# Reordering the work around the last query chain of a one-core transformer block, with the second layer norm applied by VectorE

**Profile.** The page is one execution under the profiler, slowest core; times in us unless marked ns, Lnnn a source line. Parts: engine busy times, 40 slices in busy tenths (PEclk is TensorE's granted clock), DMA queues, the critical chain, the costliest instruction groups (busy, mean ns, idle before and its releaser), DMA issues.

```text
span 130.0 us, 2546 instructions
## 1 busy us (share of the span) xinstructions
PE 122.2 (94%) x966; PEld 106.7 (82%) x966; DVE 101.4 (78%) x243; ACT 72.5 (56%) x112; POOL 53.5 (41%) x80
## 2 busy tenths in 40 slices
PE   6979999999999997699989999999999999999991
PEld 6956888888788895588865888888899899999991
DVE  0058989798979799698959849998899959995621
ACT  3000477996999360676347899988665465640000
POOL 1006020018429612168425599069976890110000
PEclk9999999999999999999999999999999999999999
DMA  4899991020000300000000000000001101112112
GB/s 146 293 388 401 415 402 52 0 64 20 0 0 0 86 3 5 0 0 5 0 0 0 0 3 8 0 0 0 5 0 40 40 8 38 40 40 81 66 60 81
DMA packets 4620, 9.06 MB, mean 70 GB/s; under 512 B 640, under 2 KB 2688, under 8 KB 4352
## 3 DMA queue, kind: packets, MB, share of 16 engines
q1 hardware_dynamic: 4608, 8.90, 19.4%
HBM read 6.80 MB, written 1.57 MB: 64 GB/s over the span
## 4 chain that ended last, share of the span: by engine, by line
PE 59%; DVE 21%; DMA 6%; issue 4%; ACT 3%; POOL 2%; SPq 2%; POOLq 0%; DVEq 0%
PE psum L433 18%; PE psum L559 9%; PE psum L560 9%; PE psum L439 8%; DMA embed<-embed_in 6%; DVE bn_stats L1003 5%; PE psum L588 4%; PE psum L475 3%; POOL bn_rstd L887 2%; PE psum L460 2%; DVE up_sign L1019 2%; DVE down_sign L1025 2%; DVE attT_lo L1050 2%; PE psum L448 2%; ACT act_qkv L740 2%
## 5 line engine op out<-in xcount | busy, mean ns | idle before, releaser
L433 PE MATMUL psum<-down_sign,gT_hi 128*128 128x256 f32 x96 | 23.6, 286 | 0.0
L433 PE MATMUL psum<-down_sign,gT_lo 128*128 128x256 f32 x96 | 23.3, 283 | 0.0
L559 PE MATMUL psum<-up_sign,x2T_hi 128*128 128x512 f32 x48 | 19.8, 412 | 0.0
L772 ACT ACTIVATE gT_hi<-psum,columns 128x512 fp32r<-128x512 f32 x24 | 15.1, 690 | 8.1 <-PE psum L439 8.1
L560 PE MATMUL psum<-up_sign,x2T_low 128*128 128x512 f32 x48 | 18.9, 393 | 0.0
L433 PEld LDWEIGHTS psum<-down_sign,gT_lo 128*128 128x128 f32 x96 | 18.4, 191 | 0.1
L433 PEld LDWEIGHTS psum<-down_sign,gT_hi 128*128 128x128 f32 x96 | 18.3, 191 | 0.1
L1083 DVE SCALAR_TENSOR_TENSOR gT_lo<-psum,columns,gT_hi 128x512 fp32r<-128x512 f32 x24 | 16.8, 743 | 1.6 <-ACT gT_hi L772 1.6
L767 ACT ACTIVATE g<-psum 128x1024 f32<-128x1024 f32 x12 | 12.3, 1028 | 5.5 <-PE psum L560 4.4
L1069 DVE BATCH_NORM_STATS2 g_stats<-g 128x6 f32<-128x512 f32 x24 | 15.2, 676 | 0.0
L740 ACT ACTIVATE act_qkv<-psum,bn_shift,bn_slope 128x512 f32<-128x512 f32 x18 | 12.7, 786 | 4.2 <-DVE bn_shift L1037 4.2
(11 more groups left out here) (97 smaller groups left out, 241.4 us busy)
## 6 DMA issues: line engine op xcount, KB each, us to landing
embed<-embed_in SPq DMA_DIRECT2D x6, 384.0 KB, 7.3
out<-h SPq DMA_DIRECT2D x12, 128.0 KB, 1.7
h<-text_in SPq DMA_DIRECT2D x2, 512.0 KB, 6.8
w_up<-w_up_in SPq DMA_DIRECT2D x1, 1024.0 KB, 9.6
w_down<-w_down_in SPq DMA_DIRECT2D x1, 1024.0 KB, 11.5
w_qkv<-w_qkv_in SPq DMA_DIRECT2D x1, 512.0 KB, 8.5
w_qkv<-w_qkv_in SPq DMA_DIRECT2D x1, 256.0 KB, 7.9
w_proj<-w_proj_in SPq DMA_DIRECT2D x1, 256.0 KB, 11.7
```

Source lines behind the costliest of these rows:

```text
L433: last = pe.matmul(dst, stationary, moving, start=(i == 0), stop=(i == len(pairs) - 1))
L559: pe.matmul(bank, x2T_hi[:, k, at], w, start=(k == 0), stop=False)
L772: act.activation(gT_hi[s % 2][:, c, :], full(("gT", c, order[s])), ACT.Copy, scale=ln_w[:, c:c + 1])\
```

**Old kernel.**

- median of 3 runs: 132.06 us (132.0 to 132.07)
- profiled execution: time / span: 131.83 us / 130.0 us
- TensorE matmul (PE) busy: 122.2 us (94%)
- weight load (PEld) busy: 106.7 us (82%)
- VectorE (DVE) busy: 101.4 us (78%)
- ScalarE (ACT) busy: 72.5 us (56%)
- GpSimd (POOL) busy: 53.5 us (41%)
- chain that ended last: PE 59%, DVE 21%, DMA 6%, issue 4%, ACT 3%, POOL 2%

**Reference program.**

```python
h = concatenate([patches(x) @ W_tok, txt], axis=1)
# attention without softmax; each branch is a batch norm over all tokens and a sigmoid
a = layernorm(h)
q, k, v = (sigmoid(4 * (batchnorm(a @ W.T) - 1)) for W in (Wq, Wk, Wv))
qk = heads(q * k) * HEAD_DIM ** -0.5
vv = einsum('bhnd,bhne->bhde', heads(v), heads(v))      # the Gram matrices
h = h + einsum('bhnd,bhde->bhne', qk, vv) @ Wp.T + bp
# feed-forward with ternary weights
t = layernorm(h)
g = gelu(t @ ternary(W_fc).T)
h = h + layernorm(g, ln_w, ln_b) @ ternary(W_proj).T
```

**Change tried.** GpSimd no longer makes the negative means and the offsets; VectorE applies the second layer norm to all six pairs as `(h - mean) * rstd`, and ScalarE's `normalise` is gone. The Gram product moves ahead of the second group's product of the last query chunk. On VectorE the two halves of `down_sign` and several steps change places; GpSimd's additions of the projection bias are cut in other pieces; TensorE transposes and multiplies the first pairs in another order, with the two row products later. Banks are assigned to match, and `down_abs` is placed over `xn`'s first layer-norm data instead of behind `up_abs`.

```diff
@@ TensorE
             qkv(Q, 1, first)
+            gram_product()
             qkv(Q, 1, second)
-            gram_product()
             qkv(Q, 1, image)
...
-            for pair in range(4, PAIRS):
-                for c in range(DIM_CHUNKS):
-                    proj(pair, c)
+            for c in range(DIM_CHUNKS):
+                proj(4, c)
             transpose_x2(0)
+            for c in range(DIM_CHUNKS):
+                proj(5, c)
...
+            pe.wait_ge(up_ready, 2)
+            up_tile(0, 0)
+            transpose_x2(1)
+            up_tile(0, 1)
+            up_tile(0, 2)
+            transpose_x2(2)
             bank = claim(("ffn_rows",))
...
-            transpose_x2(1)
-
-            pe.wait_ge(up_ready, 2)
-            up_tile(0, 0)
+            up_tile(0, 3)
+            transpose_x2(3)
             bank = claim(("rows",))
...
-            up_tile(0, 1)
-            up_tile(0, 2)
-            transpose_x2(2)
-            up_tile(0, 3)
-            transpose_x2(3)
             up_tile(1, 0)
@@ ScalarE
-            normalise(0)
             x2_hi(0)
-            normalise(1)
             x2_hi(1)
+            gelu(0, 0)
+            gelu(0, 1)
+            x2_hi(2)
             bank = full(("ffn_rows",))
...
-            gelu(0, 0)
+            gelu(0, 2)
+            x2_hi(3)
             act.activation(rows[:, :, :].rearrange("p a d -> p (a d)"), full(("rows",)), ACT.Copy)\
                 .then_inc(rows_ready, 1)
-            normalise(2)
-            gelu(0, 1)
-            normalise(3)
-            x2_hi(2)
-            gelu(0, 2)
-            normalise(4)
-            x2_hi(3)
             gelu(0, 3)
-            normalise(5)
             gelu(1, 0)
@@ GpSimd
             def second_norm_scale(pair):
                 ts = slice(first_tile(pair), first_tile(pair) + 2)
-                pool.wait_ge(norm_moment, TILES + 2 * (pair + 1))
-                pool.tensor_scalar(norm_minus_mean[:, ts], norm_moments[:, 1, ts, 0], -1.0, None, ALU.mult)\
-                    .then_inc(minus_mean_ready, 1)
                 pool.wait_ge(norm_var_ready, GROUPS + pair + 1)
                 pool.tensor_tensor(norm_rstd[:, 1, ts], norm_var[:, 1, ts], minus_half[:, 0:2], ALU.pow)\
                     .then_inc(norm_rstd_ready, 1)
-                pool.wait_ge(minus_mean_ready, pair + 1)
-                pool.wait_ge(norm_rstd_ready, GROUPS + pair + 1)
-                pool.tensor_tensor(norm_offset[:, ts], norm_minus_mean[:, ts], norm_rstd[:, 1, ts], ALU.mult)\
-                    .then_inc(offset_ready, 1)
...
-            add_bias(0, 1)
-            for j in range(2, 4):
-                bn_rsqrt(j)
-            pool.wait_ge(bn_ready, 4)
-            add_bias(1, 2)
+            add_bias(range(0, 4))
+            bn_rsqrt(qkv_index(K, 0))
+            pool.wait_ge(bn_ready, qkv_index(K, 0) + 1)
+            add_bias(range(4, 7))
+            bn_rsqrt(qkv_index(K, 1))
             for c in range(DIM_CHUNKS):
                 bn_rsqrt(qkv_index(Q, c))
...
-            add_bias(2, 0)
+                add_bias(range(7, 9) if c == 0 else range(9, TILES))
@@ VectorE
+            def second_normalise(pair):
+                dve.wait_ge(norm_rstd_ready, GROUPS + pair + 1)
+                for t in range(first_tile(pair), first_tile(pair) + 2):
+                    dve.tensor_scalar(xn[:, t, :], h[:, t, :], norm_moments[:, 1, t, 0:1],
+                                      norm_rstd[:, 1, t:t + 1], ALU.subtract, ALU.mult).then_inc(xn2_ready, 1)
...
-            ternary_down(0)
+            ternary_down(1)
             qkv_statistics(Q, 1, first)
             query_key(0, first)
-            qkv_statistics(Q, 1, second)
-            query_key(0, second)
             gram_scaled(0)
             gram_scaled(1)
+            query_key(0, second)
+            qkv_statistics(Q, 1, second)
             qkv_statistics(Q, 1, image)
...
-            ternary_down(1)
             att_lo(1, 0)
             att_lo(1, 1)
+            att_lo(1, 2)
             residual(0)
             second_norm(0)
-            att_lo(1, 2)
             att_lo(1, 3)
+            second_normalise(0)
             residual(1)
             second_norm(1)
+            x2_lo(0)
             residual(2)
-            x2_lo(0)
+            second_normalise(1)
+            residual(3)
             second_norm(2)
-            residual(3)
             x2_lo(1)
+            second_normalise(2)
+            ternary_down(0)
             second_norm(3)
             residual(4)
+            second_normalise(3)
             residual(5)
+            x2_lo(2)
             second_norm(4)
             second_norm(5)
-            x2_lo(2)
+            second_normalise(4)
+            second_normalise(5)
+            x2_lo(3)
             g_statistics(0, 0)
-            x2_lo(3)
             g_statistics(0, 1)
             g_statistics(0, 2)
```

More of the change, by code:

```diff
@@ L98, in bank_uses @@
     use(("qkv", Q, 1, first), 0)
-    use(("qkv", Q, 1, second), 6)
     use(("gram", 0), 1)
     use(("gram", 1), 5)
+    use(("qkv", Q, 1, second), 6)
     use(("qkv", Q, 1, image), 7)
@@ L124, in bank_uses @@
     proj(4, 7)
+    use(("x2T", 0), 0)
     proj(5, 6)
-    use(("x2T", 0), 0)
-    use(("ffn_rows",), 1)
-    use(("x2T", 1), 0)
     up(first, 0)
-    use(("rows",), 4)
+    use(("x2T", 1), 5)
     up(first, 1)
     up(first, 2)
-    use(("x2T", 2), 5)
+    use(("x2T", 2), 4)
+    use(("ffn_rows",), 5)
     up(first, 3)
     use(("x2T", 3), 4)
+    use(("rows",), 5)
     up(second, 0)
@@ L217, in block @@
         down_sign, _, _ = place("down_sign", [P, HIDDEN_CHUNKS * DIM], fp32r)
-        up_abs, _, after = place("up_abs", [P, DIM_CHUNKS * HIDDEN], fp32, at_x2T)
-        down_abs, _, _ = place("down_abs", [P, HIDDEN_CHUNKS * DIM], fp32, after)
+        up_abs, _, _ = place("up_abs", [P, DIM_CHUNKS * HIDDEN], fp32, at_x2T)
+        down_abs, _, _ = place("down_abs", [P, HIDDEN_CHUNKS * DIM], fp32, at_xn)
         squares, _, _ = place("squares", [P, P + HALF])
@@ L232, in block @@
         norm_rstd, _, _ = place("norm_rstd", [P, 2, TILES])
-        norm_minus_mean, _, _ = place("norm_minus_mean", [P, TILES])
-        norm_offset, _, _ = place("norm_offset", [P, TILES])
         bn_stats, _, _ = place("bn_stats", [P, 3 * DIM_CHUNKS, GROUPS * 6])
@@ L306, in block @@
         xn_ready, xn2_ready = sem("xn_ready"), sem("xn2_ready")
-        minus_mean_ready, offset_ready = sem("minus_mean_ready"), sem("offset_ready")
         xT_hi_ready, xT_lo_ready = sem("xT_hi_ready"), sem("xT_lo_ready")
@@ L722, in xT_hi @@
                 act.activation(xnT_hi[:, k, cols(group)], full(("xnT", k, group)), ACT.Copy).then_inc(xT_hi_ready, 1)
[L724 to L728, removed]
             def x2_hi(pair):
@@ L888, in bn_rsqrt, with add_bias @@
                     .then_inc(bn_rstd_ready, 1)
-            def add_bias(n, group):
-                pool.wait_ge(xn_ready, GROUP_TILES * (n + 1))
-                for t in tiles_of(group):
+            def add_bias(tiles):
+                for n in tiles:
+                    t = final_order[n]
                     pool.tensor_tensor(h[:, t, :], h[:, t, :], proj_bias[:, :], ALU.add).then_inc(biased, 1)
```

**Outcome.** Slower: a run takes 1.6% more time than it did.

The changed kernel is slower: ratio 1.0157 of the kernel before, 95% interval 1.0116 to 1.0198, which is 134.1 us on the 132.03 us of before, or 2.1 us more. Its four executions took 133.28, 133.74, 134.98 and 136.41 us, at a mean granted TensorE clock of 1.0, 1.0, 0.987 and 0.975.

A forecast was written before the change was run, and what follows sets the result against it. TensorE, busy for 94% of the span, bounds the kernel. VectorE's added 5.5 us against 4.6 us of room left 0.9 us late, plus 0.5 us of estimated waits; the sum took 132.06 + 0.9 = 133.0 us, range 131.2 to 134.0.

The forecast's parts named there:

- the orders gain about 1.0 us by the projections and 1.9 us at the up products: Around the last query chunk: fewer TensorE waits, projections about 1.0 us earlier, some 1.9 us of lead at the up projection.
- the lead is lost at the third pair of gT transposes, in a wait for VectorE: TensorE's transposes at 86.12 us take a bank VectorE half-reads by about 85.9; its lead is lost waiting there.
- VectorE is 0.9 us late by its work: Between residuals and first gT low parts: 5.5 us added against 4.6 us of room, 0.9 us late.
- another 0.5 us by waits for GpSimd's power: Each normalisation follows GpSimd's power within VectorE's own order: estimated at another 0.5 us of waits.
- The normalisations: Twelve on VectorE, 0.41 us each, estimated at 0.34 back to back: 4.1 us in all.
- the earlier start: VectorE starts the stretch from the residuals to the first gT low parts 1.0 us sooner.
- the moved ternary half: On VectorE, now between the residuals and the first low parts of gT: 1.4 us added.
- VectorE had idled: Before two low parts of x2T VectorE idled 1.56 and 2.02 us, counted as room for added work.
- TensorE is therefore 0.5 to 1.5 us late: After the wait for VectorE at the gT transposes, TensorE goes on 0.5 to 1.5 us later than before.
- 0.9 us at the end: TensorE's delay passes to the end of the kernel, taken as 0.9 us on 132.06 us.
- the clock: TensorE's granted clock: the prediction names no change in it and gives it no time.

**Why the prediction was right in direction and wrong in size.**

**The main cause.** VectorE, given the twelve normalisations of the second layer norm, starts the low parts of gT 1.85 us later (87.02 us against 85.17). TensorE may write into these banks only when VectorE has read them, so it starts its third pair of gT transposes at 87.82 instead of 86.12 us. Behind that TensorE is nearly full, so the end moves about as much: by 1.3 and 1.7 us in the two executions whose clock stayed at 1.0. The kernel before with nothing changed but the normalisation on VectorE took 133.5 us (ratio 1.0145), though there TensorE waited earlier, 1.29 us for a low part of x2T. The changed kernel with the normalisation back on ScalarE took 131.12 us (0.9952): the orders gain, the normalisation costs. The two parts add up to +1.0%, and the two executions at a clock of 1.0, 133.5 us on average, are 1.1% above before. With the normalisations left on VectorE, but two statistics of `g` put behind the first low parts of gT, the kernel took 131.73 us (1.0002), so what costs in the changed kernel is that VectorE comes late to these low parts. The other 0.5 of the measured 2.1 us comes from a fallen clock, which is taken up last.

**That the orders gain about 1.0 us by the projections and 1.9 us at the up products: right in kind, the second too large.** The first residual starts at 59.20 us, 1.28 us earlier than before (60.48), and the up products of the second group 1.4 us earlier. With the orders alone, 0.43 us of that went in a wait for VectorE that is there even without the normalisations, 0.9 us was left at the third pair of gT transposes, and 0.5 us reached the end.

**That the lead is lost at the third pair of gT transposes, in a wait for VectorE: right.** The trace shows that wait, 1.64 us, and another of 0.86 us at the x2T transposes just before, which the prediction did not name.

**That VectorE is 0.9 us late by its work and another 0.5 us by waits for GpSimd's power: too small.** Those two terms give 1.4 us; measured 1.85. The normalisations took 4.7 us of VectorE's order instead of 4.1 (five pairs of 0.65 us from start to next start, and one of 1.48), because the last two doubled, 1.56 us for the pair against 0.73, beside GpSimd's additions to `h`, which start 0.06 us earlier. The waits for the power were 1.0 us instead of 0.5, and a low part of x2T waited 0.4 us that was not counted. That is 1.5 us more than the prediction had. Some 1.1 us came off again: the earlier start was 1.28 instead of 1.0 us, the moved ternary half took 1.2 instead of 1.4, VectorE had idled 3.8 us before instead of 3.6, and an attention low part of 0.3 us went ahead of the first residual. So the sum was nearer the truth than its terms, which is luck.

**That TensorE is therefore 0.5 to 1.5 us late, and 0.9 us at the end: this is the step that failed.** The prediction's own terms said 1.4 us, but its sum took 0.9, which is the lateness without the 0.5 us of waits, and gives no reason for it. TensorE starts these transposes when VectorE is done, so a lead of its own takes nothing off the delay: 1.70 of VectorE's 1.85 us arrived there, the other 0.15 being what TensorE had in hand before. At the end it was 1.3 and 1.7 us in the two executions with the clock at 1.0, where 0.9 was forecast.

**What the prediction put at nothing: the clock.** In the profiled execution TensorE, busy for 2.50 of 5 us in the waits, was then granted 0.50 of its clock for 6 us. With ten extra products put into those waits the kernel took 133.43 us (ratio 1.013), so most of the loss remains without a fallen clock, and the clock stayed at 0.998 or more in four executions; with two statistics of `g` behind the low parts, so that those waits were gone, it stayed at 0.999 or more in ten. In the changed kernel two of four had it at 0.987 and 0.975. With so few, how often it falls stays open. The execution at 0.987, 134.98 us, is in the ratio: the other two alone average 133.5 us, so about 0.5 of the 2.1 us comes from it. The Trainium skill, "TensorE: Matmul & The Clock Gate", section "What's actually happening", says that the clock is gated between two rates by how busy TensorE has recently been; the rows agree, 1.00 and 0.50, before and after the idle stretch.

**What to carry to other kernels.**

An engine that is busy for 78% of the span can still have no room where it matters: count the work that moves to it against its idle time in that stretch, with the new waits of its own order, and when a buffer is handed over just in time (85.9 against 86.12 us here) pass nearly the whole lateness on (1.7 of 1.85 us), with no credit for the other engine's lead. Part a change into its halves early: here the reordering was worth 0.5% by itself and carried a move that cost 1.5%. A stall on TensorE can cost twice, once as the wait and, in two of four executions here, once in the clock that follows it.

**What the runs showed of the hardware.**

- A VectorE `tensor_scalar` from SBUF to SBUF, 0.41 us for 128x256, took 0.82 us while GpSimd added two SBUF tiles (0.74 us each), in the changed kernel and with the normalisation moved alone. ScalarE's normalisations of two tiles beside the same additions took 1.09 and 1.10 us before, and 1.08 to 1.10 without them. The Trainium skill, "SBUF — State Buffer", section "Who interferes with whom", says that VectorE and GpSimd share a pair of ports which `tensor_scalar` can take if its operands meet certain conditions, and that ScalarE waits on nobody. The rows fit, but no row shows whether the conditions were met here. For this instruction the link rests on the times standing together, and no run shows how much of the loss its doubling makes.
- A VectorE subtraction of two SBUF tiles shows the same with the additions moved. It took 1.23 us beside GpSimd's additions of the projection bias, in the kernel before and with the normalisation moved alone. In the four kernels that cut these additions in other pieces, so that they are over before it starts, it took 0.68 or 0.69 us. In the kernel before:

```profile
38.61 5.23 POOL L894 TENSOR_TENSOR h<-h,proj_bias 128x256 f32<-128x256 f32 x4 [0.60 <-DVE bn_shift L1037]
...
41.32 1.23 DVE L1163 TENSOR_TENSOR w_proj_lo<-w_proj,w_proj_hi 128x512 fp32r<-128x512 f32 x1
```

In the changed kernel:

```profile
35.70 2.12 POOL L872 TENSOR_TENSOR h<-h,proj_bias 128x256 f32<-128x256 f32 x3 [0.60 <-DVE bn_shift L1021]
...
41.16 0.69 DVE L1147 TENSOR_TENSOR w_proj_lo<-w_proj,w_proj_hi 128x512 fp32r<-128x512 f32 x1
```

- TensorE's granted clock fell in only some executions of one kernel: 1.0, 1.0, 0.987 and 0.975, a spread of 3.1 us in the time. The kernel before spread over 0.25 us in four executions, and over 1.2 us in the fifteen beside the experiments, with the clock at 0.997 or more in all fifteen.
